# Attention and mixture-of-experts layer: six down projections in three rounded passes, and the last group's halves in another order

**Profile.** One profiled execution on the slowest core, in us unless ns is written; L12 is line 12 of the kernel. 1 busy time (PEld: TensorE's weight loads), 2 busy tenths in 40 slices (PEclk: granted clock), 3 DMA queues, 4 the chain that ended last, 5 costly groups with the idle time before them and its releaser, 6 DMA issues.

```text
span 170.3 us, 3097 instructions; the slowest of 8 cores (168.4 to 170.3 us)
## 1 busy us (share of the span) xinstructions
PE 162.8 (96%) x1048; PEld 106.0 (62%) x1048; DVE 107.1 (63%) x219; ACT 98.3 (58%) x195; POOL 94.0 (55%) x114
## 2 busy tenths in 40 slices
PE   5989999999999899999999999999999999999992
PEld 2467888787775446657554545576666767654762
DVE  2769788799646635471145364898989898861221
ACT  3458745544561512214434037399999999998650
POOL 4266922592065399999999251255646464252410
PEclk9999999999999999999999999999999999999998
DMA  5899995288344899987895553000000000000022
GB/s 107 191 256 345 203 106 50 36 157 166 71 87 117 206 244 241 252 225 194 222 222 102 102 99 56 4 0 0 0 6 0 4 0 0 4 0 0 4 62 65
DMA packets 12408, 17.91 MB, mean 105 GB/s; under 512 B 2600, under 2 KB 6184, under 8 KB 12200
## 3 DMA queue, kind: packets, MB, share of 16 engines
q1 hardware_dynamic: 11336, 15.58, 36.6%
q0 software_dynamic: 784, 2.00, 9.1%
q10 hardware_dynamic: 272, 0.13, 0.3%
HBM read 13.90 MB, written 0.66 MB: 85 GB/s over the span
## 4 chain that ended last, share of the span: by engine, by line
PE 67%; DMA 11%; DVE 8%; ACT 4%; issue 3%; SPq 3%; POOL 3%; DVEq 0%; POOLq 0%; ACTq 0%
PE sums_ps L1167 15%; PE sums_ps L1266 10%; PE score_pair L1248 6%; PE quad L1218 6%; DMA raw<-wt_rows 6%; PE quad L1086 5%; PE quad L1088 4%; PE quad L1087 4%; DMA raw<-in_wu 4%; PE quad L1197 4%; PE misc_ps L1248 2%; PE sums_ps L1082 2%; DVE hidden L879 2%; POOL hidden L488 1%; DMA wt_rows<-wt 1%
## 5 line engine op out<-in xcount | busy, mean ns | idle before, releaser
L488 POOL TENSOR_TENSOR hidden<-hidden,raw 128x512 f32<-128x512 f32 x32 | 39.7, 1278 | 4.8 <-DMA raw<-wt_rows 4.5
L544 POOL TENSOR_SCALAR_AFFINE_SELECT hidden<-hidden 128x512 f32<-128x512 f32 x32 | 20.0, 637 | 37.3 <-ACT hidden L697 37.3
L697 ACT ACTIVATE hidden<-score_pair 128x512 f32<-128x512 f32 x54 | 30.5, 599 | 14.5 <-PE score_pair L1248 8.7
L923 DVE TENSOR_REDUCE parts<-quad 128x4 f32<-128x1024 f32 x28 | 33.5, 1216 | 5.1 <-PE quad L1218 3.8
L585 ACT ACTIVATE hidden<-quad 128x512 f32<-128x512 f32 x34 | 20.0, 599 | 26.7 <-PE quad L1088 22.1
L879 DVE TENSOR_TENSOR hidden<-quad,hidden 128x512 f32<-128x512 f32 x34 | 23.1, 688 | 17.9 <-ACT hidden L585 13.8
L1167 PE MATMUL sums_ps<-hidden,wd 128*128 128x512 f32 x66 | 31.6, 605 | 0.8 <-POOL hidden L488 0.7
L1086 PE MATMUL quad<-xt_hi,gate_up 128*128 128x512 f32 x66 | 28.0, 424 | 0.8 <-DVE gate_up L779 0.6
L1088 PE MATMUL quad<-xt_lo,gate_up 128*128 128x512 f32 x66 | 26.0, 395 | 0.0
L1087 PE MATMUL quad<-xt_hi,gate_up 128*128 128x512 f32 x66 | 26.0, 394 | 0.0
L1218 PE MATMUL quad<-gate_up,kq_rows 64*128 64x512 f32 (+1 forms) x84 | 24.9, 404 | 0.1
(11 more groups left out here) (168 smaller groups left out, 228.6 us busy)
## 6 DMA issues: line engine op xcount, KB each, us to landing
raw<-wt_rows SPq DMA_DIRECT2D x30, 256.0 KB, 4.6
kq_rows<-kq_split SPq DMA_DIRECT2D x36, 64.0 KB, 2.3
wd<-in_wd SPq DMA_DIRECT2D x1, 1088.0 KB, 7.6
raw<-in_wg SPq DMA_DIRECT2D x3, 256.0 KB, 6.5
raw<-in_wu SPq DMA_DIRECT2D x3, 256.0 KB, 7.4
kq_rows<-in_fixed POOLq DMA_DIRECT2D x4, 192.0 KB, 5.4
kq_rows<-kq_split POOLq DMA_DIRECT2D x12, 64.0 KB, 3.7
raw<-wt_rows SPq DMA_DIRECT2D x4, 128.0 KB, 3.8
```

The source lines that it names most:

```text
L488: pool.tensor_tensor(slot, slot, spread[:, c % SPREAD_RING, r % CHUNK, :], ALU.mult).then_inc(weighted, 1)
L697: act.activation(weight_pieces(chunk, pair), score_pieces(chunk, bank("score", n, p)), ACT.Exp).then_inc(score_free, 1)
L923: V.tensor_reduce(out[:, (4, 5, 3, None, 2)[r], :], ps.rearrange("p a (m k) -> p (a m) k", m=PAIRED), AX.X, ALU.max, negate=True).then_inc ...
```

**Timings so far.**

- median of 3 runs: 171.24 us (171.21 to 172.44)
- profiled execution: its own time / span: 172.01 / 170.3 us
- spans of the 8 cores: 168.4 to 170.3 us
- granted TensorE clock, 8 cores: 0.997 to 1.0
- busy, of the slowest core: PE 162.8 us (96%), PEld 106.0, DVE 107.1 (63%), ACT 98.3 (58%), POOL 94.0 (55%)

**Computes.**

```python
x = L0_attn_x                                   # 16 x 512 x 128, f32
xn = _layernorm(x, axis=-1)
x = x + attn(xn) + ffn(xn)

# attn
q, k, v = heads(x @ Wq.T + bq), heads(x @ Wk.T + bk), heads(x @ Wv.T + bv)
scores = einsum('bhqd,bhkd->bhqk', q, k) / sqrt(Dh) + alibi
weights = softmax(where(causal, scores, -inf))
y = einsum('bhqk,bhkd->bhqd', weights, v)
return y @ Wo.T + bo

# ffn
outs = einsum('eti,ehi->eth', silu(g) * u, expert_down)   # g, u: t x 32 x 64
final = (gathered(outs, topk_idx) * topk_w).sum(1)
return final + mlp(x, shared_gate, shared_up, shared_down)
```

**Modification.** Units 25 to 30 of `down` (the second sequence's experts, between the first attention products of the tail) are no longer one fp32 product but three products of rounded parts: high weights with high hidden, low weights with high hidden, high weights with low hidden. ScalarE rounds the weights of these units once (`round_down`, 128x768, after unit 20) and each unit's hidden values (`round_hidden`, 128x512); VectorE subtracts to get the remainders (`split_down`, `split_hidden`). The high parts take ring slots that are free by then, the low parts overwrite the hidden values, and the rounded weights take the place of `xt_raw`.

In the last group the first half's two products come first, its sums are moved by VectorE instead of ScalarE, and its turn, the turn of its heads and its output projection stand between the second half's products and turns. The first half product of the late unit 33 is issued after score step 5 of the last group instead of after the turns.

```diff
--- before.py
+++ after.py
@@ -48,6 +48,10 @@
 
 LATE = 1
 SOON = ALL_UNITS - LATE
+
+FINE = range(25, 31)
+FINE_TILES = slice((FINE.start - UNITS) * P, (FINE.stop - UNITS) * P)
+SPLIT_DOWN_AT = 21
 CHUNK, SPREAD_RING = 2, 4
 CHUNKS = B * PAIRS // CHUNK
 W_CHUNKS = [(0, 2), (2, 5), (5, 9), (9, 13), (13, 17)]
@@ -146,7 +150,9 @@
 
 
         x_rows = held("x_rows", [P, ALL_TILES, D])
-        xt_raw = held("xt_raw", [D, B, S])
+        with ExitStack() as inner:
+            xt_raw = inner.enter_context(nc.sbuf_tensor("xt_raw", [D, B, S], F32))
+        wd_hi = held("wd_hi", [P, B * S], F32R)[:, 0:len(FINE) * P]
         xt_hi, xt_lo = held("xt_hi", [D, B, S], F32R), held("xt_lo", [D, B, S], F32R)
         const = held("const", [P, C_END])
         ident = const[:, C_IDENT:C_IDENT + P]
@@ -173,7 +179,9 @@
         k_apart = [gate_up[:, n % 2 * PAIRED:(n % 2 + 1) * PAIRED, n // 2 * S:(n // 2 + 1) * S] for n in range(APART)]
         UNITS_APART = S // P
 
-        hidden = held("hidden", [P, HIDDEN_RING, S])
+        with ExitStack() as inner:
+            hidden = inner.enter_context(nc.sbuf_tensor("hidden", [P, HIDDEN_RING, S], F32))
+        hidden_r = held("hidden_r", [P, HIDDEN_RING, S], F32R)
         weights = [hidden[:, n * PER:(n + 1) * PER, :] for n in range(TILES)]
 
         wd = held("wd", [P, WIDE])
@@ -214,6 +222,10 @@
 
 
         with ExitStack() as inner:
+            inner.enter_context(nc.sbuf_tensor("below", [P, B * P], F32))
+            wd_lo = inner.enter_context(nc.sbuf_tensor("wd_lo", [P, len(FINE) * P], F32R))
+
+        with ExitStack() as inner:
             def late(name, shape, dt=F32):
                 return inner.enter_context(nc.sbuf_tensor(name, shape, dt))
 
@@ -245,6 +257,8 @@
         gate_full, gate_free, up_full = sem("gate_full"), sem("gate_free"), sem("up_full")
         hidden_full, weighted = sem("hidden_full"), sem("weighted")
         summed = sem("summed")
+        down_rounded, down_split = sem("down_rounded"), sem("down_split")
+        hidden_rounded, hidden_split = sem("hidden_rounded"), sem("hidden_split")
         ffn_free = sem("ffn_free")
 
         misc_full, misc_free = sem("misc_full"), sem("misc_free")
@@ -366,6 +380,10 @@
 
         def of(b):
             return slice(b * TILES, (b + 1) * TILES)
+
+        def high_part(k):
+
+            return hidden_r[:, PER * TILES + 1 + FINE.index(k), :]
 
         def weighted_before(k):
 
@@ -583,6 +601,19 @@
 
                     act.wait_ge(summed, k - HIDDEN_RING + 1)
                 act.activation(hidden[:, place(k), :], gate_ps[k % 2], ACT.Silu).then_inc(gate_free, 1)
+
+            def round_down():
+
+                act.wait_ge(wd_in, 16)
+                act.wait_ge(has_xt, 1)
+                act.wait_ge(score_full, BANK_READY["values", B - 1])
+                act.copy(wd_hi, wd[:, FINE_TILES]).then_inc(down_rounded, 1)
+
+            def round_hidden(k):
+
+                act.wait_ge(summed, UNITS - 1)
+                act.wait_ge(weighted, weighted_before(k))
+                act.copy(high_part(k), hidden[:, place(k), :]).then_inc(hidden_rounded, 1)
 
             def finish_ffn(b):
                 act.wait_ge(summed, (UNITS, SOON)[b])
@@ -676,6 +707,8 @@
                     act.copy(wqk_hi[:, :, :], wqk_raw[:, :, :]).then_inc(attn_rounded, 1)
                 if k == SPREAD_AT:
                     copy_weights()
+                if k == SPLIT_DOWN_AT - 1:
+                    round_down()
                 for n in (1, 2):
                     for j in range(PAIRED):
                         if k == K_APART_AT[n][j]:
@@ -703,17 +736,32 @@
                     act.wait_ge(sums_turned, n + 1)
                 act.copy(sums_t[:, :], sums_ps[:, :]).then_inc(sums_moved, 1)
 
-            def half_moves(h):
-
-                _, columns = half(h)
-                act.wait_ge(multiplied, (NG - 1) * TILES + (HALF + 1, HALF + TILES)[h])
+            def move_second_half():
+
+                _, columns = half(1)
+                act.wait_ge(multiplied, (NG - 1) * TILES + HALF + TILES)
                 act.wait_ge(sums_turned, NG)
-                act.copy(sums_t[:, columns], half_sums_ps[h]).then_inc(sums_moved, 1)
-
+                act.copy(sums_t[:, columns], half_sums_ps[1]).then_inc(sums_moved, 1)
+
+
+            fine = iter(FINE)
+
+            def round_more(count):
+                for _ in range(count):
+                    round_hidden(next(fine))
 
             for n in range(NG - 1):
-                for p in range(5):
-                    exponentials(n, p)
+                if n == 0:
+                    round_more(2)
+                    for p in range(3):
+                        exponentials(n, p)
+                    round_more(3)
+                    exponentials(n, 3)
+                    round_more(1)
+                    exponentials(n, 4)
+                else:
+                    for p in range(5):
+                        exponentials(n, p)
                 if n:
                     move_sums(n - 1)
                 for p in range(5, TURN_AT):
@@ -729,8 +777,7 @@
             move_sums(n - 1)
             for p in range(4, NS):
                 exponentials(n, p)
-            half_moves(0)
-            half_moves(1)
+            move_second_half()
             for h in range(2):
                 _, columns = half(h)
                 act.wait_ge(half_heads, h + 1)
@@ -878,6 +925,15 @@
                 slot = hidden[:, place(k), :]
                 V.tensor_tensor(slot, up_ps[k % 2], slot, ALU.mult).then_inc(hidden_full, 1)
 
+            def split_down():
+                dve.wait_ge(down_rounded, 1)
+                dve.wait_ge(misc_free, MISC_FREE["wt", 0])
+                V.tensor_tensor(wd_lo[:, :], wd[:, FINE_TILES], wd_hi.bitcast(F32), ALU.subtract).then_inc(down_split, 1)
+
+            def split_hidden(k):
+                dve.wait_ge(hidden_rounded, FINE.index(k) + 1)
+                V.tensor_tensor(hidden_r[:, place(k), :], hidden[:, place(k), :], high_part(k).bitcast(F32), ALU.subtract).then_inc(hidden_split, 1)
+
             def add_ffn(b):
                 if b:
                     dve.wait_ge(sums_turned, 1)
@@ -961,6 +1017,13 @@
 
                     dve.wait_ge(result_out, b * 16)
                 V.tensor_tensor(result[:, :, :], misc_ps[:, :].rearrange("p (t d) -> p t d", t=TILES), x_rows[:, b * TILES:(b + 1) * TILES, :], ALU.add).then_inc(misc_free, 1)
+
+            def move_first_half():
+
+                _, columns = half(0)
+                dve.wait_ge(multiplied, (NG - 1) * TILES + HALF)
+                dve.wait_ge(sums_turned, NG)
+                V.tensor_copy(sums_t[:, columns], half_sums_ps[0]).then_inc(sums_moved, 1)
 
             def half_divide(h):
                 tiles, _ = half(h)
@@ -1018,9 +1081,23 @@
                         dve.wait_ge(fixed_in, FIXED_LANDED)
                         dve.wait_ge(up_full, UNITS + UNITS_APART)
                         set_apart(0, [j], k_rows, C_OWN, k_apart, k_apart_full[0])
-
-            for r in range(4):
-                maximum(1, r)
+                if k == SPLIT_DOWN_AT:
+                    split_down()
+
+            fine = iter(FINE)
+
+            def split_more(count):
+                for _ in range(count):
+                    split_hidden(next(fine))
+
+            split_more(2)
+            maximum(1, 0)
+            maximum(1, 1)
+            split_more(2)
+            maximum(1, 2)
+            split_more(1)
+            maximum(1, 3)
+            split_more(1)
             for n in range(NG - 1):
                 maximum(n + 1, 4)
                 split_maxima(n + 1)
@@ -1038,6 +1115,7 @@
             divide(NG - 2)
             for b in range(B - 1):
                 add_up(b)
+            move_first_half()
             for h in range(2):
                 half_divide(h)
             for h in range(2):
@@ -1164,6 +1242,14 @@
                 else:
 
                     pe.wait_ge(hidden_full, k + 1)
+                if k in FINE:
+                    at, low = tile(FINE.index(k)), hidden_r[:, place(k), :]
+                    pe.wait_ge(down_split, 1)
+                    pe.wait_ge(hidden_split, FINE.index(k) + 1)
+                    pe.matmul(ffn_ps[:, :], wd_hi[:, at], high_part(k), start=False, stop=False)
+                    pe.matmul(ffn_ps[:, :], wd_lo[:, at], high_part(k), start=False, stop=False)
+                    pe.matmul(ffn_ps[:, :], wd_hi[:, at], low, start=False, stop=k == SOON - 1).then_inc(summed, 1)
+                    return
                 pe.matmul(ffn_ps[:, :], wd[:, tile(u)], hidden[:, place(k), :], start=u == 0, stop=k in (UNITS - 1, SOON - 1)).then_inc(summed, 1)
 
             def late_down(k, h):
@@ -1445,6 +1531,7 @@
             scores(n, 3)
             scores(n, 4)
             scores(n, 5)
+            late_half()
             scores(n, 6)
             turn_sums(n - 1)
             for b in range(B - 1):
@@ -1453,19 +1540,18 @@
             scores(n, 8)
```

(9 more changed lines are left out.)

**Estimate beforehand.** The prediction took TensorE, never waiting between 93 and 105 us, as the bound there, with fp32 down projections in its chain. Terms -1.4 + 0.6 + 0.1 - 0.3 = -1.0 us gave 170.2 us, range 169.2 to 171.4.

**After the run.** The kernel now needs 3.4% more time.

| | before | after |
|---|---|---|
| median | 171.23 us (170.72 to 172.44, 4 runs) | 178.03 us (177.03 to 179.74, 4 runs) |
| ratio, 95% interval | | 1.0335 [1.0279, 1.0391] |
| profiled execution: its own time / span | 172.01 / 170.3 us | 179.74 / 178.0 us |
| spans of the other seven cores | 168.4 to 170.3 us | 167.9 to 169.4 us |
| lowest granted clock of a core | 0.997 | 0.981 (the core of 178.0 us) |

A forecast was written before the change was run, and what follows sets the result against it.

The forecast's parts named there:

- Gain of the three passes: TensorE's seven down projections between 93 and 105 us: six as three 0.23 us passes, 6.6 to 5.2 us, -1.4 us.
- Contention between VectorE and GpSimd: Six VectorE subtractions, about 0.65 us each, queue with GpSimd's weighing; last two pairs or maxima's split up to 0.6 us late.
- strongest way to end slower: Subtractions and GpSimd delay each other at all six, group 1's maxima 3 us late, TensorE waits each split: 173.0 us.
- Rounding and splitting the weights: Weights of 128x768, near 47 to 50 us: may hold TensorE some tenths, mostly absorbed by a later wait, +0.1 us.
- The last stretch: End of kernel: late half product moves into a ScalarE wait, one turn precedes the last products; about -0.3 us.

**Why the prediction was wrong.**

**Main cause.** The forecast was 170.2 us, 1.0 us less than before; the changed kernel took 178.03 us. The change puts VectorE subtractions with both inputs in SBUF beside a train of GpSimd products that also read SBUF. On some cores such a subtraction is not let in between two products but only when the whole train has ended: 9.0 us for an instruction of 0.68 us, on one core of eight in the profile. VectorE's next reductions come late, TensorE stands for 5.1 us more than on an undisturbed core, and then works at 1.2 instead of 2.4 GHz (granted clock 0.50), which costs another 2.5 us. With one unused subtraction as the only addition the kernel before took 178.23 us where it otherwise took 172.34 us, as slow as with the whole change. With the change whole, and GpSimd made to wait at four of its products for the first four subtractions, it took 0.9968 [0.9939, 0.9997] of the time before.

The Trainium skill, "SBUF — State Buffer", section "Who interferes with whom", says that a VectorE instruction with two SBUF inputs contends with a GpSimd instruction that reads SBUF, and one with at most one SBUF input outside the two-port modes does not. The traces agree: the product with one input in PSUM took 0.68 us right ahead of the shut-out subtraction. The same page of the Trainium skill, section "Summary: rules for kernel authors", also says that the second of the two to issue is blocked until the first finishes. That fits a core that went well, where the second subtraction took 1.49 us and was through 0.5 us after the end of one product. It does not fit the slow core: there the subtraction waited not only for the product that had begun before it, but for six more and a mask that all began after it.

**Gain of the three passes: right in kind, too large.** Forecast for the six down projections in three rounded passes, and the one fp32 projection ahead of them: 1.4 us less, from 6.6 to 5.2 us. Measured on an undisturbed core: 2.45 + 1.59 + 1.59 = 5.6 us, so 1.0 us less. The missed part is the first pass of the second and the third group, which takes 0.43 us behind other products and had been counted at 0.23.

**Contention between VectorE and GpSimd: the step that failed.** It was named, from a small VectorE instruction that took 0.85 us beside GpSimd and 0.17 us elsewhere, and put at 0.6 us, as if each subtraction had a short wait behind GpSimd. On undisturbed cores the waits were short (0.7 to 1.9 us for each subtraction, the work included), and cost less than forecast: the whole stretch with the six projections became 0.9 us shorter there, of 1.0 us that its projections gained. What was missing is the case in which VectorE loses every turn. It cost 7.6 us on the slow core of the profile (5.1 us of standing and 2.5 us at half clock) in place of the 0.6 us, and with eight cores of which the slowest counts it is met in nearly every run: six of 32 core spans were long, and that was enough for all four runs. (One of the six has a trace; for the other five the same loss is inferred.) The forecast's strongest way to end slower, 173.0 us, had the right engines, but summed moderate delays of all six subtractions; in the traces one single subtraction took it all (9.01 us here, 9.51 and 8.46 us in two kernels with unused subtractions), and TensorE's clock was not in the forecast.

**Rounding and splitting the weights: about right.** Counted at 0.1 us. The split took 0.95 us at 48.9 us; on an undisturbed core TensorE's rounded passes from 46 to 51.6 us stay at 0.23 or 0.24 us but for two of 0.28 and 0.33 us, 0.15 us more together. No run has this part alone.

**The last stretch: no gain shown.** Forecast for the new order of the last group's halves and the earlier half product: 0.3 us less. With this part of the change alone the kernel took 1.0002 [0.9973, 1.0031] of before. Chain of waits of that kernel's slowest core, where the earlier half product (L1183) and the split turn (L1316) stand:

```profile
157.14 0.26 PE quad L1255
157.40 0.56 PE score_pair L1255 x7
157.96 0.64 PE quad L1183 x4
158.60 0.43 PE quad L1255 x2
...
161.18 0.79 PE sums_ps L1273 x16
161.96 0.65 PE quad L1273 x16
162.61 0.37 PE misc_ps L1316 x2
162.98 1.04 PE quad L1273 x16
...
167.12 0.42 DVE result L989
```

From the end of the products ahead of it (157.14 us) to the next score step (158.60 us) it took 1.46 us, in the kernel before 1.17 us (157.66 to 158.83 us): the half product fills the wait and runs over by 0.3 us. From the first half product of the last group to the last addition's end it took 6.36 us (161.18 to 167.54 us), before 6.09 us (161.52 to 167.61 us). What comes back is behind it: from the last addition to the end of the span 2.3 us and not 2.7 us. A likely reason is that the first half's store is out of the way by then; no run tests it.

**Net.** With the train cut short by the four waits the change is worth 0.3%, about 0.55 us by the ratio (0.05 to 1.0 us by its interval), where 1.0 us had been forecast, a size that this interval just allows.

**What to carry to other kernels.**

Before a VectorE instruction with two SBUF inputs is put into VectorE's idle time, look at what GpSimd does there: if it is a train of products without a gap, count not one of them but the whole train as the possible delay, and look at all cores, since the slowest of eight sets the time. A semaphore by which GpSimd waits at chosen places until VectorE is through cuts the train short: here four waits brought back 3.6%, and subtractions that were shut out even so stood 2.3 to 2.9 us instead of 9. One of ten runs was still about 3 us long. An input in PSUM in place of one of the two in SBUF may avoid the conflict; here only the product of 0.68 us speaks for it, and no kernel was changed that way. In the traces the wait of TensorE had a second price as well, products at half clock for several us after it.

**What the runs showed of the hardware that was not expected.**

- A VectorE subtraction of 128x512 takes 0.68 us without GpSimd beside it. In the changed kernel one took 9.01 us, and in the kernel with a single unused subtraction 9.51 us, behind seven GpSimd products and a mask, the last six products and the mask begun after it; in both it was through 0.5 us after the train's end. On other cores of the same execution it took 0.7 to 1.9 us at the same place. What decides between the two was not found.
- Where GpSimd was made to stop for VectorE, a subtraction that had been shut out took 2.27 to 2.91 us (four cores of sixteen, in two kernels): it was through 0.5 us after GpSimd's last product, whichever that was.
- Where the subtractions get in, the GpSimd product is stretched: 1.73 us on a core that went well, where one of the train on the slow core took 1.29 us.
- The clock that TensorE is granted fell while it stood and stayed down while it worked again. On the core of 178.0 us TensorE had no product from 93.8 to 98.9 us; the clock was 1.00 until 96 us, 0.73 from 96 to 98, 0.50 from 98 to 102, in which its products began again, and 1.00 from 104 us.
